# Neighbourhood attention: P and V as two f16 parts with three products each, the sums turned before their reciprocals

### What does this kernel compute?

```python
qkv = (x @ w_qkv).reshape(B, H, W, 3, nh, e)
qkv = jnp.transpose(qkv, (3, 0, 4, 1, 2, 5))
q, k, v = (qkv[0], qkv[1], qkv[2])
q = q * e ** (-0.5)
kg = k[:, :, ih[:, :, None, None], iw[None, None, :, :], :]
scores = jnp.einsum('nhije,nhiajbe->nhijab', q, kg)
attn = jax.nn.softmax(scores.reshape(B, nh, H, W, K * K), axis=-1)
...
o = jnp.einsum('nhijab,nhiajbe->nhije', attn, vg)
o = jnp.transpose(o, (0, 2, 3, 1, 4)).reshape(B, H, W, D)
return o @ w_out
```

### Which lines change?

V is held as two f16 parts, `Vh` (ScalarE's copy) and `Vl` (VectorE's difference). P gets a factor of 4096 through the bias of the exponential, stays in f32, and is split in two f16 parts: `Ph` by ScalarE for even heads and by VectorE for odd ones, `Pl = P - Ph` by GpSimd for every head. `output` makes three f16 products in place of one in f32, and runs three iterations behind the turned scores. The sums are no longer spread ahead of the reciprocal: `turn_sums` brings them to 128x8 (positions on the partitions), VectorE inverts these, ScalarE copies each to 32 columns (`widen`), and `spread_inverse` turns that back into a bank, which VectorE multiplies with `OTr`. The loop is 4 iterations longer, and later steps are moved by 1 to 4 iterations.

```diff
-        PT = ctx.sb("n_PT", [P, 3, 2, KN])
+        PT = ctx.sb("n_PT", [P, 3, 2 * KN])
+        Ph = ctx.sb("n_Ph", [P, 3, 2 * KN], F16)
+        Pl = ctx.sb("n_Pl", [P, 3, 2 * KN], F16)
         OTr = ctx.sb("n_OTr", [P, 2, L])
-        rec = ctx.sb("n_rec", [P, 2, L])
+        inv = ctx.sb("n_inv", [P, 2, QT, HG])
+        rec = ctx.sb("n_rec", [P, 2, QT, P])
...
-        LAST = HEADS + 6
-        values = lambda t0, t1: V[:, VPAD + t0 * NH * P:VPAD + t1 * NH * P].rearrange("p (x c) -> p x c", c=P)
+        LAST = HEADS + 10
...
-                pool.memset(V[:, :], 0.0).then_inc(cleared, 1)
+                pool.memset(Vh[:, :].bitcast(F32), 0.0).then_inc(cleared, 1)
+                pool.memset(Vl[:, :].bitcast(F32), 0.0).then_inc(cleared, 1)
                 pool.memset(nmT[:], 0.0).then_inc(cleared, 1)
+                pool.memset(lift[:, :], math.log(4096.0)).then_inc(cleared, 1)
                 pool.wait_ge(cleared, 1)
-                pool.memset(values(0, NT)[:, :, HE:HE + 1], 1.0).then_inc(cleared, 1)
+                pool.memset(values(Vh, 0, NT)[:, :, HE:HE + 1], 1.0).then_inc(cleared, 1)
+                for n in range(HEADS):
+                    if n % 2:
+                        pool.wait_ge(p_vec, n // 2 + 1)
+                    else:
+                        pool.wait_ge(p_act, n // 2 + 1)
+                    if n >= 3:
+                        pool.wait_ge(summed, n - 2)
+                    pool.tensor_tensor(Pl[:, n % 3, :], PT[:, n % 3, :], Ph[:, n % 3, :], ALU.subtract).then_inc(p_low, 1)
...
+                def invert(n):
+
+                    v.wait_ge(sums_turned, n + 1)
+                    v.reciprocal(inv[:, n % 2, :, :], ps[:, 7, 0:QT * HG].rearrange("p (q s) -> p q s", q=QT)).then_inc(inverse, 1)
+
                 def normalise(n):
 
                     b, g = divmod(n, NG3)
                     v.wait_ge(bc, n + 1)
-                    v.reciprocal(rec[:, n % 2, :], ps[:, 7, 0:L]).then_inc(inverse, 1)
-                    v.wait_ge(inverse, n + 1)
                     if b >= 2:
                         v.wait_ge(o_proj, b - 1)
-                    v.tensor_tensor(OT[:, b % 2, g, :], OTr[:, n % 2, :], rec[:, n % 2, :], ALU.mult).then_inc(normed, 1)
+                    v.tensor_tensor(OT[:, b % 2, g, :], OTr[:, n % 2, :], ps[:, 7, 0:L], ALU.mult).then_inc(normed, 1)
...
+                v.wait_ge(cleared, 2)
+                for n in range(NT // 2):
+                    v.wait_ge(v_hi, n + 1)
+                    v.tensor_tensor(values(Vl, 2 * n, 2 * n + 2)[:, :, 0:HE], ps[:, n, 0:2 * C].rearrange("p (x e) -> p x e", e=HE),
+                                    values(Vh, 2 * n, 2 * n + 2)[:, :, 0:HE], ALU.subtract).then_inc(v_sb, 1)
+
+                def high_part(n):
+
+                    v.wait_ge(expd, n + 1)
+                    if n >= 3:
+                        v.wait_ge(summed, n - 2)
+                    v.tensor_copy(Ph[:, n % 3, :], PT[:, n % 3, :]).then_inc(p_vec, 1)
...
+                    if n % 2 == 0 and 2 <= n <= HEADS:
+                        high_part(n - 1)
                     if b + 1 < NB and h < NH // 2:
                         top((b + 1) * NH + 2 * h)
                         top((b + 1) * NH + 2 * h + 1)
-                    if b + 1 < NB and h == 7:
+                    if b + 1 < NB and h == 10:
                         take_tops(b + 1)
-                    if n >= 6 and (n - 6) % HG == 0 and (n - 6) // HG < GROUPS:
-                        normalise((n - 6) // HG)
-                    if n >= 17 and (n - 17) % NH == 0:
-                        add((n - 17) // NH)
+                    if n >= 7 and (n - 7) % HG == 0 and (n - 7) // HG < GROUPS:
+                        invert((n - 7) // HG)
+                    if n >= 10 and (n - 10) % HG == 0 and (n - 10) // HG < GROUPS:
+                        normalise((n - 10) // HG)
+                    if n >= 21 and (n - 21) % NH == 0:
+                        add((n - 21) // NH)
...
-                        act.wait_ge(summed, n - 2)
-                    act.activation(PT[:, n % 3, :, :].rearrange("p k q -> p (k q)"), ps[:, 2 + n % 2, 0:2 * KN], ACT.Exp).then_inc(expd, 1)
+                        act.wait_ge(p_low, n - 2)
+                    act.activation(PT[:, n % 3, :], ps[:, 2 + n % 2, 0:2 * KN], ACT.Exp, bias=lift[:, :]).then_inc(expd, 1)
+                    if n % 2 == 0:
+                        act.wait_ge(expd, n + 1)
+                        if n >= 3:
+                            act.wait_ge(summed, n - 2)
+                        act.activation(Ph[:, n % 3, :], PT[:, n % 3, :], ACT.Copy).then_inc(p_act, 1)
...
+                def widen(n):
+                    act.wait_ge(inverse, n + 1)
+                    if n >= 2:
+                        act.wait_ge(bc, n - 1)
+                    act.activation(rec[:, n % 2, :, :].rearrange("p q (s w) -> p (q s) w", s=HG),
+                                   inv[:, n % 2, :, :].rearrange("p q s -> p (q s)").unsqueeze(2).broadcast_to([P, QT * HG, P // HG]),
+                                   ACT.Copy).then_inc(widened, 1)
+
                 for n in range(LAST):
                     if n < HEADS:
                         exponentials(n)
-                    if n >= 5 and (n - 5) % HG == 0 and (n - 5) // HG < GROUPS:
-                        take_output((n - 5) // HG)
+                    if n >= 6 and (n - 6) % HG == 0 and (n - 6) // HG < GROUPS:
+                        take_output((n - 6) // HG)
+                    if n >= 8 and (n - 8) % HG == 0 and (n - 8) // HG < GROUPS:
+                        widen((n - 8) // HG)
...
-                    pe.wait_ge(expd, n + 1)
+                    pe.wait_ge(p_low, n + 1)
                     for k in range(QT):
                         at = VPAD + ((2 * b + k) * NH + h) * P - 32 * s
-                        mm = pe.matmul(bank[:, k * (L - KN):k * (L - KN) + KN], V[:, at:at + P], PT[:, n % 3, k, :],
-                                       start=False, stop=(s == HG - 1 and k == QT - 1))
+                        out, span = bank[:, k * (L - KN):k * (L - KN) + KN], slice(k * KN, (k + 1) * KN)
+                        pe.matmul(out, Vh[:, at:at + P], Ph[:, n % 3, span], start=False, stop=False)
+                        pe.matmul(out, Vh[:, at:at + P], Pl[:, n % 3, span], start=False, stop=False)
+                        mm = pe.matmul(out, Vl[:, at:at + P], Ph[:, n % 3, span], start=False, stop=(s == HG - 1 and k == QT - 1))
                     mm.then_inc(summed, 1)
 
-                def spread_sums(n):
+                def turn_sums(n):
                     pe.wait_ge(o_sb, n + 1)
-                    pe.wait_ge(inverse, n)
-                    pe.matmul(ps[:, 7, 0:L], spread[:, :], OTr[:, n % 2, :], start=True, stop=True).then_inc(bc, 1)
+                    pe.wait_ge(normed, n)
+                    for q in range(QT):
+                        mm = pe.matmul(ps[:, 7, q * HG:(q + 1) * HG], OTr[:, n % 2, q * P:(q + 1) * P],
+                                       spread[:, :].rearrange("p (s w) -> p s w", w=P // HG)[:, :, 0], start=True, stop=True)
+                    mm.then_inc(sums_turned, 1)
+
+                def spread_inverse(n):
+                    pe.wait_ge(widened, n + 1)
+                    for q in range(QT):
+                        mm = pe.matmul(ps[:, 7, q * P:(q + 1) * P], rec[:, n % 2, q, :], K["ident"][:, :], start=True, stop=True)
+                    mm.then_inc(bc, 1)
...
-                    if 2 <= n < HEADS + 2:
-                        output(n - 2)
-                    if b + 1 < NB and h == 7:
+                    if 3 <= n < HEADS + 3:
+                        output(n - 3)
+                    if b + 1 < NB and h == 10:
                         turn_tops(b + 1)
-                    if n >= 6 and (n - 6) % HG == 0 and (n - 6) // HG < GROUPS:
-                        spread_sums((n - 6) // HG)
-                    if n >= 16 and (n - 16) % NH == 0:
-                        project_out((n - 16) // NH)
+                    if n >= 7 and (n - 7) % HG == 0 and (n - 7) // HG < GROUPS:
+                        turn_sums((n - 7) // HG)
+                    if n >= 10 and (n - 10) % HG == 0 and (n - 10) // HG < GROUPS:
+                        spread_inverse((n - 10) // HG)
+                    if n >= 20 and (n - 20) % NH == 0:
+                        project_out((n - 20) // NH)
```

More of the change, by code:

```diff
@@ L12 @@
 from contextlib import ExitStack
+import math
 F32 = mybir.dt.float32
@@ L724, in neighbour_layer @@
         Kp = ctx.sb("n_K", [P, NH // 2, T], F16)
-        V = ctx.sb("n_V", [P, VPAD + NT * NH * P])
+        Vh = ctx.sb("n_Vh", [P, VPAD + NT * NH * P], F16)
+        Vl = ctx.sb("n_Vl", [P, VPAD + NT * NH * P], F16)
         nm = ctx.sb("n_nm", [P, 2, QT, NH])
         nmT = ctx.sb("n_nmT", [P, 2, L], F16)
-        PT = ctx.sb("n_PT", [P, 3, 2, KN])
+        PT = ctx.sb("n_PT", [P, 3, 2 * KN])
+        Ph = ctx.sb("n_Ph", [P, 3, 2 * KN], F16)
+        Pl = ctx.sb("n_Pl", [P, 3, 2 * KN], F16)
```

(34 more changed lines are left out.)

### Where does the old version spend its time?

One profiled execution on the slowest core, in us unless ns is written; L12 is line 12 of the kernel. 1 busy time (PEld: TensorE's weight loads), 2 busy tenths in 40 slices (PEclk: granted clock), 3 DMA queues, 4 the chain that ended last, 5 costly groups with the idle time before them and its releaser, 6 DMA issues. The chain is left out here.

```text
span 1136.8 us, 16315 instructions
## 1 busy us (share of the span) xinstructions
PE 872.0 (77%) x5650; PEld 585.3 (51%) x5650; DVE 833.0 (73%) x1651; ACT 591.2 (52%) x920; POOL 320.6 (28%) x296
## 2 busy tenths in 40 slices
PE   7689999986999675577654386999999395459990
PEld 3333333343588512222342275988988254359990
DVE  6589999985666589999957874888885514548872
ACT  2755455422433277799934244777772132159870
POOL 0026666632000022222100043222224400434445
PEclk8889999997999755555566688999999699579995
DMA  8086666503000000000000373999970201648933
GB/s 266 21 221 161 177 173 155 131 15 68 1 1 2 18 1 1 1 1 1 1 1 0 90 201 101 252 270 268 267 191 29 70 0 31 204 132 255 272 99 90
DMA packets 65937, 120.44 MB, mean 106 GB/s; under 512 B 11264, under 2 KB 40896, under 8 KB 65856
## 3 DMA queue, kind: packets, MB, share of 16 engines
q1 hardware_dynamic: 62784, 113.12, 37.2%
q0 software_dynamic: 3072, 6.30, 1.9%
HBM read 101.89 MB, written 17.50 MB: 105 GB/s over the span
## 5 line engine op out<-in xcount | busy, mean ns | idle before, releaser
L458 POOL TENSOR_TENSOR hC<-hs,Cb 128x1024 f32<-128x1024 f32 x47 | 110.8, 2358 | 125.6 <-DVE hs L497 125.6
L497 DVE TENSOR_TENSOR_SCAN hs<-ps_l,dBu 128x1024 f32<-128x1024 f32 x48 | 109.9, 2290 | 2.8 <-ACT ps_l L589 1.2
L657 PE MATMUL ps_l<-hC,selT 128*96 128x512 f32 x192 | 93.3, 609 | 1.5 <-POOL hC L458 1.5
L642 PE MATMUL ps_l<-du,sel 96*128 96x512 f32 x192 | 90.5, 593 | 1.4 <-DVE dBu L490 1.4
L589 ACT ACTIVATE ps_l<-d_sp,Am 128x1020 f32<-128x1020 f32 x48 | 53.5, 1115 | 71.5 <-DVE hs L497 71.3
L1826 POOL CAST m_h_hi<-m_h 128x512 f16<-128x512 f32 x54 | 49.0, 907 | 136.6 <-DVE m_h L1901 136.6
L1912 DVE TENSOR_TENSOR m_h_lo<-m_h,m_h_hi 128x512 f16<-128x512 f32 x62 | 42.8, 692 | 35.2 <-POOL m_h_hi L1826 33.1
L2200 PE MATMUL ps_m<-m_wd_hi,m_h_hi 128*128 128x192 f16 x248 | 63.2, 255 | 6.4 <-issue 3.5
L1519 PE MATMUL ps_l<-q_xi,identh 128*128 128x512 f16 x48 | 28.5, 594 | 48.9 <-DVE q_ex L1274 28.1
L490 DVE TENSOR_TENSOR dBu<-ps_l,Bb 128x512 f32<-128x512 f32 x96 | 60.7, 674 | 3.9 <-PE ps_l L642 3.8
L1147 POOL TENSOR_SCALAR q_e<-q_qi 128x512 int16<-128x512 f16 x48 | 29.9, 622 | 119.2 <-ACT q_qi L1414 60.6
(11 more groups left out here) (502 smaller groups left out, 2687.4 us busy)
## 6 DMA issues: line engine op xcount, KB each, us to landing
d_sp<-scan_d SPq DMA_DIRECT2D x48, 512.0 KB, 4.6
m_sta<-in_m_ua SPq DMA_DIRECT2D x25, 512.0 KB, 5.0
m_stb<-in_m_ub SPq DMA_DIRECT2D x50, 256.0 KB, 6.4
m_std<-in_m_dn SPq DMA_DIRECT2D x25, 384.0 KB, 8.1
g_std<-in_g_dn SPq DMA_DIRECT2D x15, 576.0 KB, 5.9
g_sta<-in_g_ua SPq DMA_DIRECT2D x15, 384.0 KB, 3.7
g_stb<-in_g_ub SPq DMA_DIRECT2D x30, 192.0 KB, 4.8
scratch_x<-zero SPq DMA_DIRECT2D x1, 4416.0 KB, 21.1
```

What stands on the lines that cost most here:

```text
L458: pool.tensor_tensor(hC[:, n % 2, :], hs[:, n % 2, :], Cb[:, which(n), :], ALU.mult).then_inc(weighted, 1)
L497: v.tensor_tensor_scan(hs[:, n % 2, ::step], dA(n)[:, ::step], dBu[:, n % 2, ::step], 0.0, ALU.mult, ALU.add).then_inc(scanned, 1)
L642: pe.matmul(ps[:, 4 + half, :], sel[:, n % NG, :], du[:, n // NG, half * BANK:(half + 1) * BANK], start=True, stop=True).then_inc(du_bc, 1)
L657: mm = pe.matmul(ps[0:DI, 6 + half, :], selT[:, n % NG, :], hC[:, n % 2, half * BANK:(half + 1) * BANK], start=(n == STEPS), stop=(m == ST ...
```

### How long did it take before?

| what | value |
|---|---|
| time, median of 3 runs | 1139.88 us (1135.51 to 1140.56) |
| profiled execution | 1138.9 us, span 1136.8 us |
| TensorE busy over the span | 872.0 us (77%) |
| VectorE, ScalarE, GpSimd busy | 833.0, 591.2, 320.6 us |
| window 320 to 335 us: PE, DVE, ACT, POOL busy; granted clock | 12.68, 9.69, 4.19, 0.00 us; 1.00 |
| window 335 to 350 us | 13.00, 10.66, 5.83, 0.00 us; 1.00 |
| window 350 to 365 us | 14.71, 7.61, 6.01, 0.00 us; 1.00 |
| one exponential, L867 (128x352 f32) | 463 ns, 48 of them |
| products with P, L991 | first at 311.1 us, last at 378.2 us of the span |

### What happened to the run time?

About level: a run takes 0.43% less time than it did.

The kernel after takes 1133.48 us (median of 19 runs, 1129.46 to 1142.58) against 1137.84 us before (19 runs, 1135.51 to 1143.17). The medians are 4.4 us apart; the ratio over all runs is 0.9957, 95% interval 0.9941 to 0.9972, that is 0.43% or about 4.9 us less.

The account below looks back on a forecast made before the run. TensorE was taken to set the end of the attention loop. Savings on products and reciprocals, less the added turns, filling and waits, summed to about -3 us, giving 1137 us, range 1129 to 1146.

Parts of the forecast that it names:

- Most of what it adds to other engines therefore lies off the path: Attention loop: work added to engines other than TensorE mostly lies off the path, while three buffers of P hide it.
- The f16 products, -7.5 us: TensorE, attention loop: six f16 products replace two f32 ones, 0.15 to 0.17 us less a head, 48 heads, about -7.5 us.
- The reciprocals, -3 us: VectorE: 12 reciprocals of 1758 ns removed; they delay the row maxima, for which scores wait 4.3 us; credited -3 us.
- The two turns on TensorE, +5 us: TensorE, 12 groups: the spread becomes four f32 passes turning sums and four spreading inverses, +0.4 us a group, +5 us.
- Filling and draining +1.5: Longer loop pipe, a cast and the subtraction to fill and drain: about +1.5 us, once.
- other waits +1: Waits for the turned sums and the second part of V: +1 us.
- GpSimd's subtraction, 0.81 us: GpSimd in the loop: 352 columns in 0.81 us, about 1.0 with its wait, under the loop's 1.4 us a head.
- 1.5 would turn the result, to about 1149 us: Subtraction contended by VectorE's casts takes 1.5 us a head; GpSimd paces 48 heads at 72 us or more, about 1149 us.
- the rival: The strongest way to a slower result: GpSimd, contended by VectorE's casts, paces the loop; slower as a whole had chance 0.18.

### Why was the prediction right in its number, and wrong in its reasons?

The prediction said 1137 us, range 1129 to 1146, most likely within 0.5%; measured were 1133.48 us, 0.43% faster. The time lies in the range, and 0.43% within 0.5%, though the interval of the change (0.28 to 0.59%) reaches beyond. The sum was about 3 us less, taken from 1139.88 us; the layer became 5.6 us shorter, and the kernel about 4.9 from a median of 1137.84. The sum held two badly mis-sized terms, too much credit for the products and too little for the reciprocals. That they nearly made up for each other was luck.

In what follows the layer is the stretch from its first transpose of X to the first statistics of the next layer (133.9 us before, 128.3 after), its loop runs from the first to the last of the turned scores (67.7 and 60.2 us), and its tail is the rest (10.4 and 12.2 us). Wide reciprocals are those of 128x256, as before; turned sums are the 128x8 of the change; the new order is that of the change, with the products an iteration later and later steps moved by up to 4.

**The main cause.** The gain comes from taking the 12 reciprocals of 1758 ns off VectorE. With f32 products and the new order, turning the sums alone shortened the layer from 135.7 to 131.2 us, although TensorE got about 4.4 us more work by it. With f16 products it shortened the layer from 141.9 to 128.3 us. And the f16 products pay only once the reciprocals are short: with wide reciprocals they made the layer 6.2 us longer (135.7 to 141.9), with turned sums 2.9 us shorter (131.2 to 128.3). A kernel with everything of the change, and 12 wide reciprocals added whose result nobody reads, went back up to 143.3 us. Two of these layers hold a stretch at a lower granted clock: without it the 131.2 could be up to 1.7 us shorter and the 143.3 up to 3.4 (estimates from the windows below 1.00). That takes up to 1.7 us from the 2.9 and changes no sign.

Point by point:

- *"Most of what it adds to other engines therefore lies off the path, as long as three buffers of P hide it."* This holds in the kernel after (TensorE's products wait 0.5 us for GpSimd in all) but only because VectorE is free in time. VectorE now makes half of the casts of P; with wide reciprocals GpSimd waited 34.4 us for those casts, and TensorE 7.7 us for GpSimd. The busy shares, VectorE at 8 to 11 of 15 us, did not show that: what counts is how long one instruction holds up the queue behind it. With the f16 products and wide reciprocals a cast whose input was ready at 333.04 us began at 335.66, behind a reciprocal that itself began at 333.52 and the product after it. The Trainium skill, "Perfetto Trace Analysis", section "Tensor Engine Instruction (MATMUL, LD_WEIGHTS)", says that "ACT/DVE/GPSIMD are strict FIFO"; the trace agrees.
- *The f16 products, -7.5 us.* The price on TensorE was right (0.63 to 0.45 us a head), the credit was not: with turned sums they gave 2.9 us for the layer, 4.8 for the loop, up to 1.7 of either being the clock. TensorE, without a gap in the loop with f32 products, now gets ahead of VectorE's row maxima: the weight loads of the scores wait 3.5 us for them, against 0.7. Leaving out the third product as well, 96 of 75 ns, gave another 2.7 us in its one run and not 7.2.
- *The reciprocals, -3 us.* Mis-sized. From 135.7 to 131.2 us is -4.5 net of the 4.4 us that the turns add, so about -9 gross. The waits say the same: 6.8 us at the scores and 2.3 at the projections with wide reciprocals in that order, 0.1 and 0.5 with turned sums, 8.5 us less in all. The prediction read only the 4.3 us of the scores, and credited not even those in full. That casts of P would queue behind a reciprocal, which is worth more still with f16 products (141.9 to 128.3), was not in the sum.
- *The two turns on TensorE, +5 us.* Right: 0.81 us in the group read, in place of 0.44, 4.4 us over 12 groups.
- *Filling and draining +1.5, other waits +1.* The size is close, but the runs do not part it: with f32 products and wide reciprocals the new order alone made the tail 1.1 us longer (10.4 to 11.5) and the loop 1.1, the layer 1.8 (133.9 to 135.7). The tail after, 12.2 us, also had a granted clock of 0.76, against 0.84 before and 0.85 with the order alone. The second part of V shows no cost: the stretch ahead of the loop took 55.9 us after and 55.8 before.
- *GpSimd's subtraction, 0.81 us; 1.5 would turn the result, to about 1149 us.* It took 852 ns and did not set the pace. (By the prediction's own figures, 72 us in place of 67 and 2.5 us of filling and waits, that case adds up to about 1147 us.) Yet the rival's shape, TensorE waiting for GpSimd and GpSimd for VectorE's casts, is part of what made the f16 products cost 6.2 us where the reciprocals were left wide.

### What carries over to other kernels?

Before work is spread over an engine because its busy share is low, look for its longest single instruction: whatever is put behind it in the queue waits that long, and so does every engine fed by it. Take such an instruction out first (here a reciprocal of 256 columns became one of 8); work that looks like a gain on the busiest engine may pay only after that. Two halves of a change can be worth +6.2 and -4.5 us apart and -7.4 together (135.7 to 128.3), so try them in all four combinations, in one stretch of the trace with clear ends, and look at the granted clock of that stretch before reading differences of a microsecond or two.

### What did the runs show of the hardware that was not expected?

- The exponential grew from 463 to 550 ns with the bias taken from a column of SBUF (and stayed at 463 in the kernel with f32 products, which has none): 87 ns, 48 times. ScalarE was busy 42.1 of the loop's 60.2 us after, so it had room for them; no run took them out. The Trainium skill, "ScalarE: Activation LUTs", section "What ACT_TABLE_LOAD costs", gives about 93 ns for such an operand; the 87 ns measured here are near it.
- VectorE's cast of P takes 0.30 to 0.35 us, but where GpSimd's subtraction was running it lasted until 0.20 us after that one's end. In the timeline of the kernel with f16 products and wide reciprocals:

```profile
312.03 0.85 POOL L780 TENSOR_TENSOR n_Pl<-n_PT,n_Ph 128x352 f16<-128x352 f32 x1 [45.18 <-ACT n_Ph L903]
...
312.47 0.61 DVE L847 CAST n_Ph<-n_PT 128x352 f16<-128x352 f32 x1 [0.36 <-ACT n_PT L898]
```

  The subtraction ends at 312.88 and the cast at 313.08; at 364.65 a cast of 0.78 us ends at 365.43, a subtraction at 365.23. The Trainium skill, "SBUF — State Buffer", section "Who interferes with whom", has a cast in a two-port mode and GpSimd exclude each other for a whole instruction. These rows fit that, though they do not show the mode of the cast. In the kernel after it hardly occurs: one cast of 24 took 0.61 us, the others 0.30 to 0.35.
- Some of the gain was given back in the next layer, in the profiled runs: from the first statistics of the next layer to the first transposes of the expert layer it took 260.5 us before and 262.9 after. The difference is in the output projection of the quantised attention, busy 5.5 us before and 7.9 after (groups from 380 to 700 us):

```profile
L1559 PE MATMUL ps_l<-q_wp,q_OT 96*128 96x192 f32 x32 | 5.5, 329 | 0.7 <-ACT q_OT L1439 0.7
...
L1625 PE MATMUL ps_l<-q_wp,q_OT 96*128 96x192 f32 x32 | 7.9, 424 | 0.7 <-ACT q_OT L1505 0.7
```

  It lies in 10 us windows with a granted clock of 0.79 and 0.52 (before 576 to 586 us, after 568.6 to 578.6). In both, TensorE had been at 0.50, the lower level of 1.2 GHz, in the window ahead; in the kernel after the rise comes later. All four kernels with turned sums show 7.3 to 7.9 us there, and the three whose sums get wide reciprocals, the kernel before among them, 5.5, each in one profiled execution. Why is open; no run tried it.
